# A gated attention and expert stack on one core: 16 heads written out without a loop, one-hot comparison moved behind two maxima

## The edit

The hardware loop is replaced by 16 written-out heads on every engine, so that all head numbers are constants. On VectorE the one-hot comparison of the next unit moves from the head of a unit to behind the first two row maxima of the scores, and the shares of the 30% search are cut anew. SyncE waits for the rotation tables before it asks for the next tokens, and the store of the first indices is issued earlier in the preparation.

```diff
@@ phase_prepare, sync
             sp.dma_start(head0["raw_c"], a["wc"][0]).then_inc(s_small, 16)
+            sp.dma_start(flat_indices(a["idxh"][0]), idx0h[:, :]).then_inc(s_fout, 16)
...
-            sp.dma_start(flat_indices(a["idxh"][0]), idx0h[:, :]).then_inc(s_fout, 16)
@@ phase_attention
-        SHARES = ((0, 3), (3, 5), (5, 7), (7, 10)), ((10, 13), (13, 15), (15, 17), (17, 20)), \
-                 ((20, 23), (23, 25), (25, 27), (27, 30)), ((30, 33), (33, 35), (35, 37), (37, 2 * ROUNDS + 3))
+        SHARES = ((0, 3), (3, 5), (5, 7), (7, 9)), ((9, 14), (14, 16), (16, 18), (18, 19)), \
+                 ((19, 24), (24, 26), (26, 28), (28, 30)), ((30, 35), (35, 37), (37, 40), (40, 2 * ROUNDS + 3))
 
         def loop(eng, body):
 
-            body(0)
-            with eng.Fori(1, HEADS - 1) as i:
-                body(i)
-            body(HEADS - 1)
+            for h in range(HEADS):
+                body(h)
@@ sync
             replicate(0, 0)
+            sp.wait_ge(s["rot_in"], 16)
             tokens(1, 1)
@@ vector
-                    if not last:
-                        spread(u + 1)
                     background(h, SHARES[b][0])
...
                     maxes(u, b, (0, 1))
+                    if not last:
+                        spread(u + 1)
                     background(h, SHARES[b][3])
```

## What the kernel has to compute

```python
q_hk = (hidden_q @ Wq.T).reshape(Bv, Sv, H, K)
q_big = jnp.einsum('bshk,hkq->bshq', q_hk, w_kc_q)
q_big = _apply_rope(q_big, sin_q[None, :, None, :], cos_q[None, :, None, :])
kv_r = _apply_rope(kv_c, sin_k[None], cos_k[None])
q_r = jnp.einsum('bshq,hqr->bhsr', q_big, W_qr)
k_r = jnp.einsum('bld,hdr->bhlr', kv_r, W_kr)
attn = jax.nn.softmax(jnp.einsum('bhsr,bhlr->bhsl', q_r, k_r), axis=-1)
ctx_c = jnp.einsum('bhsl,bld->bhsd', attn, kv_r)
ctx_lat = jnp.einsum('bhsd,hkd->bhsk', ctx_c, w_kc_kv)
ctx = ctx_lat.transpose(0, 2, 1, 3).reshape(Bv, Sv, H * K)
return ctx @ Wo.T
...
w = lut[idx]            # the feed-forward weights
...
threshold = jax.lax.top_k(sim, k)[0][:, :, -1:]   # k = 153 of 512
```

## Where the time went without the edit

| what | value |
|---|---|
| median of 3 runs | 2728.76 us (2726.12 to 2732.46) |
| the profiled execution | 2728.86 us, span 2727.1 us |
| TensorE matmul busy | 2467.9 us (90%) |
| VectorE busy | 2035.8 us (75%) |
| ScalarE busy | 1318.1 us (48%) |
| GpSimd busy | 1509.1 us (55%) |
| granted TensorE clock, mean | 0.952 of full speed |

### Profiler output for the unedited kernel

One profiled execution on the slowest core, in us unless ns is written; L12 is line 12 of the kernel. 1 busy time (PEld: TensorE's weight loads), 2 busy tenths in 40 slices (PEclk: granted clock), 3 DMA queues, 4 the chain that ended last, 5 costly groups with the idle time before them and its releaser, 6 DMA issues. The chain is left out here.

```text
span 2727.1 us, 48158 instructions
## 1 busy us (share of the span) xinstructions
PE 2467.9 (90%) x14872; PEld 1932.5 (71%) x14872; DVE 2035.8 (75%) x3396; ACT 1318.1 (48%) x2379; POOL 1509.1 (55%) x1273
## 2 busy tenths in 40 slices
PE   5569999999999999999999979999965999999997
PEld 2347666667666666676667668877855999999997
DVE  4358888888777878797878834666556888888885
ACT  2325554445444544454545533333313666666664
POOL 0036665566556656565556644433413777777775
PEclk7779999999999999999999989999976999999999
DMA  9687777777777676777767440101105999999996
GB/s 280 265 199 193 173 170 182 174 173 166 178 175 172 168 179 172 168 186 179 172 162 188 100 172 1 47 0 46 47 31 201 268 270 268 268 268 268 266 272 116
DMA packets 188826, 476.18 MB, mean 175 GB/s; under 512 B 46736, under 2 KB 66576, under 8 KB 179472
## 3 DMA queue, kind: packets, MB, share of 16 engines
q1 hardware_dynamic: 117920, 383.34, 51.7%
q0 software_dynamic: 28672, 67.13, 11.4%
q10 hardware_dynamic: 42096, 24.25, 3.1%
HBM read 394.53 MB, written 80.08 MB: 174 GB/s over the span
## 5 line engine op out<-in xcount | busy, mean ns | idle before, releaser
L561 POOL TENSOR_TENSOR qrot<-prod 128x512 f32<-128x512 f32 x128 | 162.4, 1290 | 367.1 <-DVE prod L923 367.1
L655 ACT ACTIVATE attn<-ps_s,nmax 128x512 f32<-128x512 f32 x256 | 175.6, 688 | 270.2 <-DVE nmax L940 270.2
L608 POOL TENSOR_TENSOR x_sb<-prod,x_sb 128x512 f32<-128x512 f32 x128 | 162.8, 1294 | 247.7 <-ACT prod L679 247.7
L599 POOL TENSOR_TENSOR qcut<-qrot,qcut 128x512 fp32r<-128x512 f32 x192 | 289.3, 1534 | 0.0
L1681 POOL DMA_INDIRECT out<-y_e,rows x128 | 229.2, 1790 | 93.5 <-DMA out<-y_e,rows 50.7
L988 DVE TENSOR_SCALAR onehot<-idxr,g_which 128x4224 bf16<-128x4224 bf16 x64 | 110.4, 1725 | 175.0 <-issue 99.2
L855 PE MATMUL ps_t<-attnT,kv 128*128 128x512 f32 x512 | 238.4, 608 | 0.7 <-ACT attnT L664 0.7
L970 DVE MAX8 top<-left 128x8 f32<-128x512 f32 x304 | 210.7, 693 | 26.4
L780 PE MATMUL ps_q<-xs,wq 128*128 128x512 f32 x768 | 190.0, 397 | 14.2 <-PEq L147 14.2
L972 DVE MATCH_REPLACE8 left<-top,left 128x512 f32<-128x512 f32 x288 | 194.7, 676 | 0.0
L1670 POOL DMA_INDIRECT xg<-via_xn,rows x128 | 134.9, 1054 | 88.2 <-PE ps_xg L1724 50.8
(11 more groups left out here) (246 smaller groups left out, 7507.9 us busy)
## 6 DMA issues: line engine op xcount, KB each, us to landing
xs<-via_xs SPq DMA_DIRECT2D x252, 512.0 KB, 5.8
idxr<-via_idxh SPq DMA_DIRECT2D x512, 132.0 KB, 5.3
raw_g<-in_w_gate SPq DMA_DIRECT2D x64, 512.0 KB, 6.2
raw_u<-in_w_up SPq DMA_DIRECT2D x64, 512.0 KB, 8.1
raw_d<-in_w_down SPq DMA_DIRECT2D x64, 512.0 KB, 5.9
idx<-in_idx SPq DMA_DIRECT2D x15, 528.0 KB, 8.4
via_lutgu<-w_gu ACTq DMA_DIRECT2D x16, 352.0 KB, 7.4
fold<-in_woT ACTq DMA_DIRECT2D x4, 1024.0 KB, 21.4
```

Of the source, the lines that this page charges most:

```text
L561: pool.tensor_tensor(qrot[:, t, :], prod[:, 2 * t, :], prod[:, 2 * t + 1, :], ALU.add)\
L599: pool.tensor_tensor(qcut[:, 1, t, :], qrot[:, t, :], qcut[:, 0, t, :], ALU.subtract)\
L608: pool.tensor_tensor(xt, prod[:, 4 + j, :], xt, ALU.add).then_inc(s["o_put"], 1)
L655: act.activation(attn[:, j, :], ps_s[j % 2][:, :], ACT.Exp, bias=nmax[:, b % 2, j:j + 1], accum_out=esum[:, b % 2, j:j + 1]).then_inc(s["e ...
```

## Expected

The prediction took TensorE to bound an ordinary attention unit (busy 20.62 of 21.10 us), VectorE close behind at 18.79 us. It summed 2728.8 - 77 - 7 - 6 = 2639 us, range 2612 to 2672.

## Timing with the edit

New time over old: 1.0166, so slower.

The changed kernel takes 2773.34 us (median; 2770.58 to 2775.21), the kernel before beside it 2727.44 us: a ratio of 1.0166, 95% interval 1.0147 to 1.0186. The change makes the kernel 46 us slower, where 2639 us was forecast.

A forecast was written before the change was run, and what follows sets the result against it.

The forecast's parts named there:

- The loop's boundaries: At the attention loop's 13 jumps back: boundary units become ordinary ones, 13 x (27.00 - 21.10) = 77 us gained.
- The strongest way to slower: In every head, written-out code's fetch cannot keep up: two stalls per head, about 2841 us; chance of slower 0.03.
- The comparison's move: In attention units: takes 1.20 us of VectorE idle time; 0.1 us gained for each of 64, 6 us.
- The start: Before the first unit ends: second index wait moves behind work TensorE needs, tables land with less traffic; 7 us gained.

## Afterwards

### Why the forecast gain of 90 us became a loss of 46 us

**The main cause.** A unit is the work for one head and one batch, 64 in all. The one-hot comparison made in it releases, through SyncE, the index copies for the unit after the next. SyncE issues these, the tokens, and at the end of a head the load of the next affinity tile, which the 30% search reads, in that order. With the comparison moved to the middle of the unit, the copies were no longer done ahead. Over the 15 changes of heads the affinity load went out 5.3 us (median; 4.9 to 8.1 us) after the search's last operation, which frees its tile, instead of 1.0 us, and landed in 12.5 us instead of 7.5 us (medians). VectorE also asked for it sooner, as the comparison no longer stood ahead of the search: 7.0 us after the tile came free, against 9.8 us in the kernel with only the loop written out. So VectorE waited for it at each change of heads, 5.3 + 12.5 - 7.0 = 10.8 us, 164.0 us in all with a wait of 1.4 us at the start. TensorE waited behind VectorE, 105.6 us in all, and ran on at its lower clock (in one such unit 0.50 granted from 811 to 813 us), and the first unit of a head took 29.75 us, against 20.64 us with only the loop written out. With that load issued ahead of the copies and nothing else altered, VectorE's wait was gone but for 1.8 us at the start, and the kernel went from 2773.3 to 2662.5 us. The new shares of the search are not what makes the load late: with the old and with the new ones the tile comes free 4.4 us before the reciprocal that ends its unit on VectorE (medians).

**The loop's boundaries: right, and too small.** Heads 1 to 14 were a loop of 14 rounds with 13 jumps back, at each of which VectorE sat idle without a wait that the profile shows. The forecast took 13 x 5.9 = 77 us for them. With the loop written out and nothing else changed the kernel went from 2724.7 to 2631.9 us, by 92.8 us. The 5.9 us came from one boundary unit of 27.00 us and one ordinary unit of 21.10 us; over all 13 the boundary units took 27.45 us, and written out 20.65 us, so the term is 88 us, and the rest comes from the other units, which also became shorter. VectorE's idle times, 7.6 us each (99.2 / 13), come with a jump back and go with it. In each of the 13 the profile's DMA rows show two packets on an instruction queue, 0.02 MB (for one, from 778.09 to 786.59 us); the 70 us from 790 to 860 us hold two in all. Which engine they are for the rows do not say. The Trainium skill, in "Runtime: NRT & Kernel Launch", section "Instruction fetch mechanics", says that a taken branch to code outside the current pages forces a fetch before execution goes on; the 13 waits and the packets in them agree with it in place and number.

**The strongest way to slower: it did not come.** It was that written-out code would stall on its own fetch in every head. The kernel with only the loop written out shows no wait until "issue" on VectorE's comparison, and is the fastest of all that were run.

**The comparison's move: the step that failed.** The forecast counted it as a matter of VectorE and TensorE within an ordinary unit, 0.1 us gained in each of 64, 6 us in all. What failed was the omission of those who wait for the comparison: SyncE waits for VectorE's semaphore before it issues the copies or anything behind them. In written-out code the change's other parts (this move, the new shares and the waits at the start) cost 2773.3 - 2631.9 = 141 us. Of that, 15 x (29.75 - 20.64) = 137 us lie in the first units of heads, where the late load acts. The ordinary units are no gain either: against those of the kernel with only the loop written out, the second of a head became shorter by 0.51 us, the third longer by 0.16 us and the fourth longer by 0.89 us (means). The forecast let one or two search operations leave the stretch behind the moved comparison; in the fourth unit it was three, and whether the move or the shares made that unit longer no run shows. Even with the affinity load in front the kernel took 2662.5 us, 30.6 us more than with only the loop written out, and with it between copies and tokens 2650.0 us in one run, so in none of the orders tried did these parts gain anything.

**Why both parts together lose.** With the comparison at the head of the unit, writing the loop out gains 93 us. With it moved, the kernel took 2782.5 us looped and 2773.3 us written out, a gain of 9 us, give or take some 3 us, as the two were timed in different sets. First units, those that follow a change of heads, took 30.07 and 29.75 us. The loop's wait and the wait for the load run at the same time, at the same place on VectorE, and the longer one, the load's, decides.

**The start: about right in size, wrong in one of its two parts.** Forecast were 7 us. The first unit ends 5.4 us earlier (VectorE's reciprocal at 177.75 us, before at 183.19 us), because the second comparison, which waited 7.2 us for index copies, no longer stands ahead of the low half that TensorE waits for. From the first comparison to that reciprocal it is 25.4 us, and 30.6 us with only the loop written out. The tables, loaded without tokens beside them, brought nothing: what first reads them runs right behind the first comparison, which waits for index copies and starts at 152.31 us, before at 152.25 us.

### What to carry to other kernels

When an operation moves on one engine, list who waits for its semaphore, and then what stands behind that wait in an engine that issues DMAs in order: a small load at the end of such a list inherits the delay of all that is ahead. Look for loads whose slack is small, here the one at the change of heads (with only the loop written out, 9.8 us from the tile's release to its next use, of which the load needed 8.8 us: 1.0 us to its issue and 7.8 us to land, medians), and give them their place in the queue or a second buffer. A wait that a profile shows can also hide a second one at the same place, so parts of a change are timed alone before their gains are added.

### What the runs showed of the hardware

The same 256 KB load landed in 3.5 us (median) ahead of the other transfers, in 7.3 us behind 8 copies of 132 KB, in 7.5 us behind tokens alone, and in 12.5 us behind copies and tokens. The Trainium skill, in "DMA: Bandwidth & Descriptors", section "Queues, rings and completion order", says that on each DMA engine descriptors of one queue are consumed in ring order; these times agree: the more stood ahead, the later the load landed.

The moved comparison also became shorter, and other operations longer: it took 1.84 us (median) before and 1.31 us after, while the search's compare (L975 before, L974 after), which reads the affinity tile, went from 0.57 to 1.52 us. On GpSimd the low halves of the query went from a mean of 1534 ns to 1278 ns, and the last addition for the looked-up weights from 368 to 777 ns. At one change of heads the longer compare (784.14 to 785.66 us) started while an addition of GpSimd ran (to 785.38 us) and ended 0.28 us behind it. Which engine held back which no run tried. The Trainium skill, in "SBUF — State Buffer", section "Who interferes with whom", says that VectorE and GpSimd share one pair of ports under an exclusive lock; that operations of these two engines lengthen and shorten with their place beside each other is in keeping with it.
